# 1/angle of the second and third chunk of a rotor recurrence: GpSimd's power in place of VectorE's reciprocal

## The chip, the cores and the metric

One core of a Trainium2 chip runs the whole program in one launch. The metric is the device time of one execution in microseconds. The time before is the median of three runs.

## What is computed

The reference is a small two-layer network on 8 sequences of 192 tokens (64 image patches and 128 text tokens) with 192 channels. Layer 0 embeds patches and text, mixes the tokens in time with a recurrence of rotations, and sends them through a mixture of 8 experts (top 2). Layer 1 has linear attention and a second mixture of experts. The change is in the recurrence:

```python
def _rodrigues(b, v):                      # b, v: (B, 64, 3)
    theta = jnp.linalg.norm(b, axis=-1, keepdims=True)
    k = b / jnp.maximum(theta, 1e-08)
    c, s = jnp.cos(theta), jnp.sin(theta)
    return v * c + jnp.cross(k, v) * s + k * jnp.sum(k * v, -1, keepdims=True) * (1.0 - c)

def step(h, xs):                           # scanned over the 192 tokens
    b_t, d_t, u_t = xs
    h_new = d_t[:, None, None] * _rodrigues(b_t, h) + u_t
    return (h_new, h_new)
```

Each of the 192 steps applies a 3x3 matrix (decay times rotation) to a vector of 3 for each of 8 x 64 = 512 blocks and adds a vector of 3.

## The kernel before

The 512 blocks lie as 128 partitions x 4 columns (NCH), so all values of one kind for 64 steps (TCH) are a tile of 128 x 256 (U = 256). The 192 steps are three chunks of 64: chunk 0 (the patches), chunks 1 and 2 (the text); the prediction calls them chunks one, two and three. For each chunk the 3x4 matrices are built ahead of the steps, by a half-angle quaternion: squares of the three components, their sum, its root (the half angle, `S.th[:, 1]`), the angle reduced by turns, sine and cosine, 1/angle (`S.rk`), the vector part `S.v`, its products, and at last the matrix entries. Chunk one is built by VectorE. Chunks two and three are built while VectorE already makes steps:

- ScalarE: squares (L504), root (L512, `theta_of`), turns (L523 to L527, `turns_of`), sine and cosine (L538 to L544, `trig_of`, the first behind a table load), squares of the quaternion (L905, L910), copies of the assembled entries out of the banks (L1000, L1002, `keep_diagonal`; L1020, `keep_off`, behind whose last copy L1025 signals `m_ready`), copies of combined pairs (L1009, `keep_pairs`) and of states (L1036).
- GpSimd: sum of the squares (L498, L499, `theta2`), what is left of the angle (L689, L690, `angle_left`), the quaternion (L698 to L702, `quaternion`, with a wait for `rk_ready` ahead of L701), products (L707 to L710, `products`), and the products of neighbouring matrices (L724, `pair_terms`), so that from step 64 on VectorE needs one step for two tokens.
- TensorE: sums of those products in the banks (L2280 to L2302, `assemble`; L2260 and L2262, `pair_sums`), and the patches' states turned back to rows (L2312, `patches_back`).
- VectorE: the steps. One step is two products (L1402, `product`) and two sums (L1409, `total`), on halves of the blocks in turn. From step 64 on `pair_steps` takes blocks of 8 pairs, each after a wait for its copy (`pair_ready`). Between the second and third block VectorE adds the patches' states to the residual (L1452).

The order on each engine is written out by hand. On VectorE the reciprocals (L551, `recip_of`) of chunks two and three stand behind step 12 and step 30, by the table `RECIP_AT = (12, 30)` at L444. On GpSimd the calls stand in this order:

```python
theta2(G, pool, link, 1)
pool.wait_ge(ev_act, 5)
late = dec[:, U:]
G.tensor_scalar(late, late, 1.0, 0.0, ALU.add, ALU.max).then_inc(twice_ready, 1)
theta2(G, pool, link, 2)
angle_left(1)
quaternion(1)
products(1)
angle_left(2)
quaternion(2)
pair_terms(0)
pair_terms(1)
products(2)
```

On ScalarE `keep_diagonal(1)`, `trig_of(2)` and `keep_off(1)` follow one another, and the third copy of `keep_off(1)` has the squares L905 of chunk three ahead of it.

Of the kernel before, what the change touches and what calls it, by code (L numbers as in the profile page):

```python
# [29 lines left out]
ALU = mybir.AluOpType  # L30
# [3 lines left out]
P = 128  # L34
# [28 lines left out]
TCH = 64  # L63
# [39 lines left out]
def build(nc, x, out):  # L103
    ctx = ExitStack()
    with ctx:
        def sb(name, shape, dt=F32):
            return ctx.enter_context(nc.sbuf_tensor(name, shape, dt))

        def sem(name):
            return ctx.enter_context(nc.semaphore(name))  # L110
# [85 lines left out]
        idxs = sb("idxs", [P, 32], I32)  # L196
        idx2 = sb("idx2", [P, 32], I32)
        partb = sb("partb", [P, 1])
        gs = sb("gs", [P, 32])
        etf = sb("etf", [1, 2, 64])  # L200
        et = sb("et", [1, 64], I32)
# [24 lines left out]
        U = NCH * TCH  # L226
# [152 lines left out]
        rk_ready = sem("rk_ready"); turns_ready = sem("turns_ready"); y_ready = sem("y_ready")  # L379
# [61 lines left out]
        BIV_BANK, DEC_BANK, INJ_BANK = (6, 7, 0), 1, (4, 5, 6)  # L441


        RECIP_AT = (12, 30)  # L444


        XT_BASE = {1: 0, 2: NPAIR, 3: NPAIR + 2}

        def trio(i):
# [34 lines left out]
        def matrix(t):  # L484
            return Mt[:, t // 2, t % 2]
# [8 lines left out]
        def theta2(ns, eng, link, c):  # L494

            S = sets[c]
            eng.wait_ge(sq_ready, c + 1)
            link(ns.tensor_tensor(S.th[:, 0], S.sq[:, 0], S.sq[:, 1], ALU.add))  # L498
            ns.tensor_tensor(S.th[:, 0], S.th[:, 0], S.sq[:, 2], ALU.add).then_inc(th2_ready, 1)  # L499

# [7 lines left out]
        def theta_of(act, c):  # L508

            S = sets[c]  # L510
            act.wait_ge(th2_ready, c + 1)
            nc.scalar.activation(S.th[:, 1], S.th[:, 0], ACT.Sqrt, bias=con[:, C_TINY:C_TINY + 1]).then_inc(th_ready, 1)  # L512

# [5 lines left out]
        def turns_of(act, link, c):  # L519

            S = sets[c]
            act.wait_ge(th_ready, c + 1)
# [24 lines left out]
        def recip_of(dve, V, c):  # L547

            S = sets[c]
            dve.wait_ge(th_ready, c + 1)  # L550
            V.reciprocal(S.rk[:, 0], S.th[:, 1]).then_inc(rk_ready, 1)  # L551
# [113 lines left out]
        def _(pool):  # L665
            link = Chain(pool, pool_self)
# [12 lines left out]
            G = nc.gpsimd  # L679
# [5 lines left out]
            def angle_left(c):  # L685

                S = sets[c]
                pool.wait_ge(turns_ready, c)
                link(G.tensor_tensor(S.nn[:, 0], S.nn[:, 0], S.th[:, 1], ALU.add))  # L689
                G.tensor_tensor(S.yy[:, 0], S.nn[:, 0], S.nn[:, 1], ALU.add).then_inc(y_ready, 1)  # L690
# [21 lines left out]
            def pair_terms(b):  # L712
# [9 lines left out]
                for k in range(3):  # L722
# [3 lines left out]
                                            first[:, :, k:k + 1, :].to_broadcast(every),  # L726
                                            ALU.mult).then_inc(term_ready, 1)

            theta2(G, pool, link, 1)


# [2 lines left out]
# [8 lines that stand above are left out]
# [93 lines left out]
            for i in range(NBP):  # L835
                c = slice(3 * i, 3 * i + 3)
# [409 lines left out]
        def _(dve):  # L1246
            link = Chain(dve, dve_self)
            V = nc.vector
# [103 lines left out]
            S = setA  # L1352
# [42 lines left out]
            def product(t, entries, s, half):  # L1395

                ch = slice(2 * half, 2 * half + 2)
                if s:

                    dve.wait_ge(scan_self[half], 2 * s)  # L1400
                turn = entries[:, ch, :, 0:3]
                V.tensor_tensor(turn, turn, slot(t)[:, ch, 0:3].unsqueeze(2).to_broadcast([P, 2, 3, 3]),  # L1402
                                ALU.mult).then_inc(scan_self[half], 1)

            def total(t, entries, s, half):

                ch = slice(2 * half, 2 * half + 2)
                dve.wait_ge(scan_self[half], 2 * s + 1)
                V.tensor_reduce(slot(t)[:, ch, 0:3], entries[:, ch], AX, ALU.add).then_inc(scan_self[half], 1)  # L1409
# [15 lines left out]
            def steps(t0, n):  # L1425

                for t in range(t0, t0 + n):  # L1430
                    for half in range(2):
                        product(t, matrix(t), t, half)
                    if t % SLOTS == 0 and t >= 2 * SLOTS:

                        dve.wait_ge(hist_copied, t // SLOTS - 1)
                    for half in range(2):
                        total(t + 1, matrix(t), t, half)

            steps(0, RECIP_AT[0])
            recip_of(dve, V, 1)  # L1440
            steps(RECIP_AT[0], RECIP_AT[1] - RECIP_AT[0])
            recip_of(dve, V, 2)
            steps(RECIP_AT[1], TCH - RECIP_AT[1])
            dve.wait_ge(m_ready, 2)
            dve.wait_ge(ev_act, 8)
            pair_steps(0)
# [1191 lines left out]
```

## Time and profile before

| what | us |
|---|---|
| median of 3 runs | 429.56 |
| lowest and highest run | 426.29, 441.27 |
| the profiled execution, whole | 425.68 |
| its span | 423.9 |
| VectorE busy in the span | 280.5 (66%) |
| GpSimd busy in the span | 221.1 (52%) |
| TensorE (matmul) busy in the span | 399.2 (94%) |

The profile is of one execution. The span runs from its first to its last recorded instruction; 1.8 us of the execution lie around it. Engine names in the rows: PE is TensorE (PEld its weight loads), DVE is VectorE, ACT is ScalarE, POOL is GpSimd. Busy shares are averages over stages that have different limits. Much of TensorE's busy time is filler (L1931) that keeps its clock up. Spans on POOL are rough.

### The profile page before, as it was taken

The page shows a single profiled execution, that of the slowest core. Times are in us where ns is not written, and L with a number is a line of the kernel's source. Part 1 is how long each engine was busy: PE and PEld are TensorE (multiplying, and loading weights), DVE is VectorE, ACT ScalarE, POOL GpSimd, SP SyncE. Part 2 cuts the span into 40 slices and gives each one's busy share as a digit, 9 for nine tenths or more (in the row PEclk, how much of TensorE's full clock was granted, in tenths as well). Part 3 has the DMA queues.
Part 4 walks back from the last instruction along what each step waited for, and adds up shares of the span by engine and source line. Part 5 has one row for each costly group of instructions (what it writes and reads, how often), then busy time and mean ns, then how long its engine had stood idle before and what let it go on. Part 6 is the DMA issues. An engine that isn't in the chain of part 4 may idle for free.

```text
span 423.9 us, 11149 instructions
## 1 busy us (share of the span) xinstructions
PE 399.2 (94%) x3945; PEld 298.9 (71%) x3945; DVE 280.5 (66%) x1302; ACT 228.6 (54%) x420; POOL 221.1 (52%) x233
## 2 busy tenths in 40 slices
PE   8999999999898999999878999979999999999993
PEld 5653755666544666666434689539999999999993
DVE  6689999889985444444594468776565555656551
ACT  1287964470675666665155115575565666656560
POOL 5323779798037677774300003455566666566524
PEclk9899689999999999999899999999999999999998
DMA  8609300010052222221599997522333333333323
GB/s 243 115 12 264 75 0 2 2 37 2 10 166 71 69 79 76 76 80 55 161 245 221 222 220 219 163 53 65 48 64 55 59 54 58 49 66 56 47 21 36
DMA packets 38921, 38.29 MB, mean 90 GB/s; under 512 B 7667, under 2 KB 36129, under 8 KB 38853
## 3 DMA queue, kind: packets, MB, share of 16 engines
q1 hardware_dynamic: 27937, 22.85, 22.5%
q0 software_dynamic: 9024, 13.44, 16.8%
q10 hardware_dynamic: 1906, 1.30, 1.0%
q8 instruction: 32, 0.52, 0.5%
q14 instruction: 22, 0.18, 0.1%
HBM read 27.73 MB, written 10.53 MB: 90 GB/s over the span
## 4 chain that ended last, share of the span: by engine, by line
DMA 24%; PE 14%; issue 5%; DVE 4%; ACT 2%; POOL 1%; POOLq 1%; SPq 0%; DVEq 0%; ACTq 0%
DMA out<-a,idx 21%; PE bank L2497 2%; PE bank L2098 2%; DMA xn<-expert_rows 2%; PE bank L2386 1%; PE bank L2143 1%; DVE h L1759 1%; PE bank L2467 1%; POOL out L809 1%; PE bank L2418 1%; PE bank L2392 1%; PE bank L2440 1%; DMA reg<-xn_rows,idxs 1%; DMA expert_rows<-a,idx 1%; DVE st L1270 1%
## 5 line engine op out<-in xcount | busy, mean ns | idle before, releaser
L809 POOL DMA_INDIRECT out<-a,idx x31 | 50.6, 1632 | 46.4 <-DMA out<-a,idx 32.8
L789 POOL DMA_INDIRECT reg<-xn_rows,idxs x59 | 57.7, 978 | 25.3 <-issue 14.0
L2098 PE MATMUL bank<-reg,xT 64*128 64x128 f32 x1116 | 69.2, 275 | 0.2 <-DVE reg L1671 0.2
L2143 PE MATMUL bank<-reg 64*128 64x192 f32 x744 | 65.6, 323 | 0.0
L2098 PEld LDWEIGHTS bank<-reg,xT 64*128 64x128 f32 x1116 | 65.2, 188 | 0.4 <-DVE reg L1671 0.4
L2143 PEld LDWEIGHTS bank<-reg 64*128 64x128 f32 x744 | 60.0, 187 | 0.0
L1105 ACT ACTIVATE reg<-reg 128x1152 f32 x31 | 36.1, 1163 | 33.8 <-PE bank L2143 33.8
L1931 PE MATMUL bank<-con 128*128 128x512 bf16 x195 | 48.2, 397 | 0.0
L1700 DVE TENSOR_SCALAR a<-bank,gs 128x192 f32<-128x192 f32 x31 | 13.0, 418 | 53.3 <-PE bank L2143 53.3
L797 POOL DMA_INDIRECT expert_rows<-a,idx x28 | 27.6, 986 | 14.3 <-DVE a L1697 8.2
L1697 DVE COPY a<-bank 128x192 f32<-128x192 f32 x28 | 10.0, 357 | 36.2 <-PE bank L2136 36.2
L1931 PEld LDWEIGHTS bank<-con 128*128 128x128 bf16 x195 | 19.0, 103 | 21.0 <-issue 3.1
L2081 PE MATMUL bank<-reg,xTs 96*64 (+1 forms) x112 | 33.2, 419 | 0.0
L2084 PE MATMUL bank<-xT,xTs 96*64 96x288 f32 (+1 forms) x112 | 33.2, 419 | 0.0
L1671 DVE TENSOR_SCALAR reg<-bank,gb 128x128 f32<-128x128 f32 x93 | 32.3, 403 | 0.0
L1124 ACT ACTIVATE xT<-reg 97x576 f32 x28 | 19.1, 682 | 23.8 <-PE bank L2136 23.8
L2133 PE MATMUL bank<-reg 96*64 x168 | 31.9, 326 | 0.0
L2136 PE MATMUL bank<-xT,reg 96*64 96x192 f32 x168 | 31.9, 326 | 0.0
L838 POOL TENSOR_SCALAR onep<-rs 128x3 f32<-128x3 f32 x4 | 0.9, 230 | 53.3 <-DVE nm L1282 53.3
L2133 PEld LDWEIGHTS bank<-reg 96*64 96x64 f32 x168 | 22.7, 136 | 7.5
L1088 ACT ACTIVATE reg<-bank 128x384 f32<-128x384 f32 x31 | 15.2, 490 | 16.0 <-PE bank L2098 16.0
L2136 PEld LDWEIGHTS bank<-xT,reg 96*64 96x64 f32 x168 | 22.7, 136 | 0.0
(373 smaller groups left out, 871.6 us busy)
## 6 DMA issues: line engine op xcount, KB each, us to landing
reg<-in_w2b SPq DMA_DIRECT2D x8, 576.0 KB, 10.1
reg<-in_w1b SPq DMA_DIRECT2D x8, 288.0 KB, 9.9
reg<-in_w1a SPq DMA_DIRECT2D x8, 216.0 KB
reg<-in_w2a SPq DMA_DIRECT2D x8, 216.0 KB
reg<-in_w1b SPq DMA_DIRECT2D x8, 192.0 KB, 7.4
xn_rows<-xn SPq DMA_DIRECT2D x3, 384.0 KB, 2.8
reg<-in_patchT SPq DMA_DIRECT2D x2, 512.0 KB, 5.4
reg<-xn_rows,idxs POOLq DMA_INDIRECT x59
```

The source lines that it names most:

```text
L789: pool.indirect_dma_start(xs[:, i % RING, 0:(D, D2)[l]], None, xd[l], bass.IndirectOffsetOnAxis(ap=idxs[:, i:i + 1], axis=0)).then_inc(xs_ ...
L797: pool.indirect_dma_start(ybuf, bass.IndirectOffsetOnAxis(ap=idx2[:, i:i + 1], axis=0), ys[:, i % YRING, :], None).then_inc(scat[i % YRING ...
L809: pool.indirect_dma_start(out, bass.IndirectOffsetOnAxis(ap=idx2[:, i:i + 1], axis=0), ys[:, i % YRING, :], None, compute_op=ALU.add).then ...
L1105: nc.scalar.activation(w2r[:, p, :], w2b.rearrange("p e c n -> p (e c n)")[:, bass.ds(e * W2R, W2R)], ACT.Copy).then_inc(w2r_act, 1)
L1671: ins = V.tensor_scalar(dst[:, k], src[:, :, 64 * k:64 * k + 64], gb2[:, 0, k:k + 1], gb2[:, 1, k:k + 1], ALU.mult, ALU.add)
L1931: MM(bank[bk][:, :], con[:, 0:P // 2].bitcast(BF16), con[:, 0:2 * P].bitcast(BF16), start=True, stop=True)
L2081: MM(bank[2 + p][0:GR, 0:hid], xTs[0:r, p, k, 0:GR], w1v[0:r, bass.ds(e * (NK * hid) + k * hid, hid)], start=(k == 0), stop=(k == NK - 1))
L2084: ins = MM(bank[2 + p][GR:P, 0:hid], xTs[0:r, p, k, GR:P], w1u[0:r, i % 3, k * hid:(k + 1) * hid], start=(k == 0), stop=(k == NK - 1))
L2098: ins = MM(bank[2 + 2 * p + a][:, c * P:(c + 1) * P], w1r[rs, p, col:col + hc], xT64[rs, p, k, :], start=(c == 0 and k == 0), stop=(c == n ...
L2133: MM(bank[6 + p][0:GR, 0:D], hTs[0:r, p, c * P:c * P + GR], w2v[0:r, bass.ds(e * (nhc * D) + c * D, D)], start=(c == 0), stop=(c == nhc - 1))
L2136: ins = MM(bank[6 + p][GR:P, 0:D], hTs[0:r, p, c * P + GR:(c + 1) * P], w2u[0:r, i % 2, c * D:(c + 1) * D], start=(c == 0), stop=(c == nhc ...
L2143: ins = MM(bank[Y_BANKS[i == NT - 1][a]][:, 0:D], hT2[rs, p, c * P:(c + 1) * P], w2r[rs, p, c * D:(c + 1) * D], start=(c == 0), stop=(c == ...
```

## The change

GpSimd gets a tile `minus` of one column, set to -1.0 ahead of its first work on chunk two. In `angle_left`, ahead of the wait for the turns, it waits for the angle and raises it, element by element, to the power in that column; the result goes to `S.rk`, and the same semaphore as before is raised. VectorE's two reciprocals amid the steps, and the table of their places, are gone. VectorE's reciprocal of chunk one stays.

```diff
+        minus = sb("minus", [P, 1])
...
-        RECIP_AT = (12, 30)
...
             def angle_left(c):
 
                 S = sets[c]
+                pool.wait_ge(th_ready, c + 1)
+                G.tensor_tensor(S.rk[:, 0], S.th[:, 1], minus[:, 0:1].to_broadcast([P, U]), ALU.pow).then_inc(rk_ready, 1)
                 pool.wait_ge(turns_ready, c)
                 link(G.tensor_tensor(S.nn[:, 0], S.nn[:, 0], S.th[:, 1], ALU.add))
                 G.tensor_tensor(S.yy[:, 0], S.nn[:, 0], S.nn[:, 1], ALU.add).then_inc(y_ready, 1)
...
+            link(G.memset(minus[:, :], -1.0))
             theta2(G, pool, link, 1)
...
-            steps(0, RECIP_AT[0])
-            recip_of(dve, V, 1)
-            steps(RECIP_AT[0], RECIP_AT[1] - RECIP_AT[0])
-            recip_of(dve, V, 2)
-            steps(RECIP_AT[1], TCH - RECIP_AT[1])
+            steps(0, TCH)
```

GpSimd's order before, from the sum of chunk three's squares to the quaternion of chunk two (`reg` and `a` are the regions that hold the chunks' buffers):

```order
L498 TENSOR_TENSOR reg<-reg 128x256
L499 TENSOR_TENSOR reg<-reg 128x256
L689 TENSOR_TENSOR a<-a,reg 128x256
L690 TENSOR_TENSOR a<-a 128x256
L698 TENSOR_TENSOR reg<-reg 128x256
```

The same place now (lines ahead of `angle_left` have moved up by two):

```order
L496 TENSOR_TENSOR reg<-reg 128x256
L497 TENSOR_TENSOR reg<-reg 128x256
L687 TENSOR_TENSOR reg<-reg,minus 128x256
L689 TENSOR_TENSOR a<-a,reg 128x256
L690 TENSOR_TENSOR a<-a 128x256
L698 TENSOR_TENSOR reg<-reg 128x256
```

The power stands between the sum of the squares and the two additions. GpSimd's order before, from the products of chunk two to the quaternion of chunk three:

```order
L707 TENSOR_TENSOR a<-a 128x512
L708 TENSOR_TENSOR a<-a 128x256
L710 TENSOR_TENSOR a<-a,reg 128x768
L689 TENSOR_TENSOR reg<-reg 128x256
L690 TENSOR_TENSOR reg<-reg 128x256
```

The same place now:

```order
L707 TENSOR_TENSOR a<-a 128x512
L708 TENSOR_TENSOR a<-a 128x256
L710 TENSOR_TENSOR a<-a,reg 128x768
L687 TENSOR_TENSOR reg<-reg,minus 128x256
L689 TENSOR_TENSOR reg<-reg 128x256
L690 TENSOR_TENSOR reg<-reg 128x256
```

The second power stands between the products of chunk two and the additions of chunk three. The rest of GpSimd's order, and that of TensorE and ScalarE, is as before.

## Rows read from the trace of the kernel before

**Rows 1.** Timeline of VectorE: start us, us, instruction, [idle before, releaser].

```profile
30.39 0.43 DVE L1364 TENSOR_TENSOR reg<-reg 128x256 f32<-128x256 f32 x1
...
45.79 0.27 DVE L1409 TENSOR_REDUCE bank<-reg 128x6 f32<-128x24 f32 x2
45.97 1.74 DVE L551 RECIPROCAL reg<-reg 128x256 f32<-128x256 f32 x1
47.63 0.19 DVE L1402 TENSOR_TENSOR reg<-reg,bank 128x18 f32<-128x18 f32 x2
...
70.79 0.27 DVE L1409 TENSOR_REDUCE bank<-reg 128x6 f32<-128x24 f32 x2
71.01 0.26 DVE L1402 TENSOR_TENSOR reg<-reg,bank 128x18 f32<-128x18 f32 x2
71.22 0.27 DVE L1409 TENSOR_REDUCE bank<-reg 128x6 f32<-128x24 f32 x2
71.54 0.26 DVE L1402 TENSOR_TENSOR a<-a,bank 128x18 f32<-128x18 f32 x2
...
78.99 1.34 DVE L1452 TENSOR_TENSOR h<-h,bank 128x384 f32<-128x384 f32 x2 [0.39 <-PE bank L2312]
```

**Rows 2.** Timeline of TensorE's matmuls, chunks two and three and the first pairs.

```profile
44.05 5.18 PE L2237 MATMUL bank<-rw,xT 96*128 96x8 f32 x32
...
50.53 1.03 PE L1931 MATMUL bank<-con 128*128 128x512 bf16 x2
...
62.42 0.59 PE L2302 MATMUL bank<-a,reg 128*128 128x256 f32 x2
64.21 1.12 PE L2280 MATMUL bank<-reg 128*128 128x512 f32 x2 [1.20 <-ACTq L1025]
...
70.12 0.50 PE L2262 MATMUL bank<-reg,con 128*128 128x96 f32 x2
...
78.06 1.53 PE L2312 MATMUL bank<-con,reg 128*64 128x128 f32 x24
```

**Rows 3.** Timeline of ScalarE, from the table load for the sine on.

```profile
46.26 1.28 ACT L538 ACT_TABLE_LOAD   x1
47.55 0.42 ACT L538 ACTIVATE reg<-a 128x256 f32<-128x256 f32 x1
...
59.22 0.42 ACT L538 ACTIVATE reg<-reg 128x256 f32<-128x256 f32 x1
...
62.21 0.42 ACT L905 ACTIVATE reg<-reg 128x256 f32<-128x256 f32 x1
63.05 1.07 ACT L1020 ACTIVATE reg<-bank 128x512 f32<-128x512 f32 x1 [0.42 <-PE bank L2302]
...
70.66 0.49 ACT L1009 ACTIVATE a<-bank 128x384 f32<-128x384 f32 x1 [0.73 <-PE bank L2262]
```

**Rows 4.** Timeline of GpSimd, work on chunks two and three.

```profile
38.62 2.25 POOL L498 TENSOR_TENSOR reg<-reg 128x256 f32<-128x256 f32 x1 [9.55 <-ACT reg L504]
...
41.65 1.94 POOL L734 TENSOR_SCALAR reg<-reg 128x512 f32<-128x512 f32 x1
...
45.85 0.72 POOL L690 TENSOR_TENSOR a<-a 128x256 f32<-128x256 f32 x1
...
53.09 1.27 POOL L707 TENSOR_TENSOR a<-a 128x512 f32<-128x512 f32 x1
...
57.57 0.72 POOL L690 TENSOR_TENSOR reg<-reg 128x256 f32<-128x256 f32 x1
```

**Rows 5.** Windows of TensorE: length us, busy us (count), granted clock, DMA share, GB/s.

```profile
46.00:56.00 10.00, 10.00 (x31) 0.50 0.00 1
63.00:64.20 1.20, 0.02 (x1) 1.00 0.00 0
64.21:78.06 13.85, 13.85 (x46) 1.00 0.01 2
```

**Rows 6.** Window of VectorE in the last pair steps, with the same columns.

```profile
87.60:107.00 19.40, 19.25 (x165) 1.00 0.06 22
```

## The prediction

> **What bounds the kernel now.** The change touches the recurrence alone, about 41 to 107 us of a span of 423.9 us, so I read that stage engine by engine. The timeline of VectorE comes first: from its first step it runs steps back to back, and the two reciprocals that the change removes stand between them. The reader should look for two things there: what one reciprocal costs, and where VectorE next has to wait [rows 1]. A reciprocal holds up the step behind it: a sum starts at 45.79, the next product at 47.63, 1.84 us later, where two steps without one between them follow at 0.22 us (sum at 70.79, product at 71.01). That is 1.62 us; the second, of chunk three, is alike. Together 3.2 us of VectorE's time.
>
> VectorE is not the bound behind them, though. Its plain steps end at 71.5 us, and the next product, of the pair matrices, comes at 71.54, 0.32 us behind the last sum and so 0.1 late; at 78.99 it has waited 0.39 us for TensorE's L2312 [rows 1]. Going back from there: L2312 starts at 78.06 on a TensorE that is busy for all of the 13.85 us since 64.21 [rows 5], where its chunk-three assembly began after 1.20 us of waiting for ScalarE's L1025, which signals that the chunk-two matrices are complete [rows 2]. The last of those copies runs at 63.05 on ScalarE, behind the sine and cosine of chunk three, which begin at 59.22 [rows 3]. The first pair block comes out of the same chain: TensorE's L2262 at 70.12, ScalarE's copy L1009 at 70.66 to 71.15, VectorE at 71.54 [rows 1 to 3]. So what sets the end of this stage is the chain GpSimd, ScalarE, TensorE, ScalarE, and VectorE arrives just in time for it.
>
> **The change, part by part.** *Removed: two reciprocals, 3.2 us of VectorE.* I cost this gain at nothing. VectorE would reach the pair blocks at 68.3 instead of 71.5 us and wait there for a block that is copied by 71.15, then for L2312, which TensorE's unbroken run from 64.21 sets and not VectorE [rows 5]. Bounds: 0 if that chain stands, -3.2 us if VectorE after all set it.
>
> *Added: a memset and a semaphore wait.* The memset of one column falls into GpSimd's 9.6 us of idle time before L498 [rows 4]: nothing. The wait for the angle is met by then: GpSimd found the turns ready when it came to L689, and they are made from that angle. Nothing.
>
> *Added: two powers on GpSimd, each put ahead of two additions (L689, L690) that the sine of its chunk waits for.* Everything behind them on GpSimd's queue moves by their length: the additions, the quaternion, the products, the pair terms. Call one power's length t.
>
> Slack, chunk two: L690 ends at 45.85 + 0.72 = 46.57 us, but the sine starts at 47.55, because ScalarE is loading its table until 47.54 [rows 3, 4]. About 0.9 us of a power is hidden there. Chunk three: L690 ends at 58.29, its sine starts at 59.22, again 0.9 us [rows 3, 4]. Behind it ScalarE's third copy waits 0.42 us for TensorE [rows 3], which is hidden as well. TensorE's chunk-two work moves later too, but by one power at most, and its last matmul for that copy ends at 63.0 us [rows 2]; ScalarE, which has two powers ahead of it, comes to it later still. Sum: the delay of the chain is 2t - 0.9 - 0.9 - 0.4 = 2t - 2.2 us, and not below 0. Without the cover (table load, earlier copies) it would be 2t.
>
> *What is t?* No row shows a power. The lower bound is a plain GpSimd tensor_tensor of this size: L690 takes 0.72 us [rows 4]. That power would be hidden whole. For the upper bound I take a logarithm, a product and an exponential as 29 separate operations, each a whole pass at 0.72 us: 20.9 us. Between them I go by the nearest rows in which GpSimd does one more operation on a column: L734, with an addition and a maximum, takes 1.94 us on 512 columns, L707, with one multiplication, 1.27 [rows 4]. The second operation thus costs about 0.67 us on 512 columns, 0.335 on 256. With 20 operations (an estimate: some eight for a logarithm, eight for an exponential, four for the product and the exponent's bits) t = 0.72 + 19 x 0.335 = 7.1 us. I take that, because operations on values that stay in registers are nearer to the second operation of L734 than to a pass of their own. The ends kept for the range are 0.72 and 20.9.
>
> The GPSIMD Engine Reference of the Trainium skill (section 3.1, Elementwise) speaks both for and against it: GpSimd needs some 2.6 cycles for an element with two inputs, and loops of three operations or more run at about three operations a cycle. By it 20 operations would be 6.7 cycles at 1.2 GHz, an estimate of 1.4 us for 256 columns, and the sum would be about +0.6 us. The same page's section 7 (Performance pitfalls) gives 4 cycles an operation for a chain in which each needs the one before, which would make an estimate of 17 us and a sum of +32. L734 against L707 lies between the two.
>
> *TensorE's clock.* It stood at 0.50, the lower level of 1.2 GHz, from 46 to 56 us, after matmuls of 8 columns (L2237) from 44 us on [rows 2, 5]; through the idle 63.0 to 64.2 us it stayed at 1.00 [rows 5]. With long powers TensorE idles several microseconds ahead of chunk three. If the clock falls there, and takes as long to come back as it did from L1931 at 50.53 to 56 us [rows 2, 5], 5.5 us run at half speed and 2.75 us are lost. Bounds 0 and 2.75; I take 0, since the one idle stretch of this stage left it alone.
>
> *Propagation.* From 87.6 to 107 us VectorE is busy for 19.25 of 19.4 us [rows 6], with the pair steps and what opens the routing behind them; a delay at 71.54 and 78.99 is carried on whole.
>
> Sum: 2 x 7.1 - 2.2 = +12.0 us, nothing off for the reciprocals. The profiled execution took 425.7 us; it would take 437.7. The median of the three runs, 429.56, stands 3.9 us above the profiled execution; on it the forecast is 429.56 + 12.0 = 441.6 us, 2.8% slower. Two per cent are 8.6 us, about what a measurement of this kernel can tell from no change; t decides it from (8.6 + 2.2) / 2 = 5.4 us on.
>
> **Rivals.** *1. The power is nearly a plain pass*, at most two further operations behind the first: t from 0.72 to 0.72 + 2 x 0.335 = 1.4 us. The delay is at most 2 x 1.4 - 2.2 = 0.6 us: 429.6 to 430.2. For it: an operation of this size takes GpSimd 0.72 us beside VectorE's steps. Against: L734 shows that a second operation is not free. The packed loop of the page named above (the Trainium skill's GPSIMD Engine Reference, section 3.1) would put the time here.
>
> *2. The power costs GpSimd what a reciprocal costs VectorE, in the ratio to a plain operation.* The reciprocal takes 1.74 us, a plain tensor_tensor on the same columns 0.43 [rows 1], four times. t = 4.05 x 0.72 = 2.9 us, delay 3.6, time 433.2. This is the rival on the other side, not slower: its place is GpSimd's queue ahead of L689, its price 2t - 2.2, and it holds as long as t stays below 5.4 us. For it: both make 1/angle of the same columns. Against: a reciprocal is one fixed function, a power has to treat any exponent.
>
> *3. VectorE is the bound*, and its 3.2 us come back: 426.4 us. It needs a power below 0.9 us, and that L2312 does not wait for TensorE's queue. Against it are the unbroken row of matmuls from 64.21 us and the 0.39 us that VectorE already waits.
>
> *4. The power runs in sequence, a pass or more an operation* (t from 21 us): 2 x 20.9 - 2.2 + 2.75 = +42.4, about 472 us and more. For it: no row shows GpSimd doing anything of the kind fast.
>
> **How the numbers follow.** Chances: my forecast (t of 5.4 to 21 us, 438 to 472 us) 0.38; rival 1 0.17; rival 2, with t of 1.4 to 5.4 us, 0.27; rival 3 0.02; rival 4, beyond 472 us, 0.15; 0.01 for a gain that I don't see. Slower by over 2%: 0.38 + 0.15 = 0.53. Within 2%: 0.17 + 0.27 + 0.02 = 0.46, as 426.4 is within 2% too. Faster: 0.01. The range runs from 428 us (no delay, with the scatter of the runs) to 472: it leaves out rivals 3 and 4. The likeliest case alone has 438 to 472.
>
> **What would show it.** In the changed kernel's profile: GpSimd's two new rows on 256 columns, whose length I put at 7.1 us each; no reciprocal between VectorE's steps; the sine of chunk two later by t - 0.9 and of chunk three by 2t - 1.8; a wait of VectorE at the first pair block of about 12 + 3.2 us; the granted clock between. The forecast is wrong if the power takes below 5.4 us, if the sine's delay doesn't reach the first pair block whole, or if VectorE's time goes down by the reciprocals' 3.2 us.

## The result, and the profile after

Ten runs of each kernel, in turn, gave a median of 510.2 us after the change and 427.58 before. The changed kernel is slower, by a ratio of 1.196 with a 95% interval of 1.191 to 1.201. The ratio leaves out the few runs that came out over 1.5% above the fastest of their kernel, so it is not the quotient of the two medians. The profiled execution has a span of 505.7 us against 423.9, so 81.8 us more. The forecast was 441.6 us with a range up to 472; the loss is 83 us instead of 12.

The first thing to read is the profile's page of the changed kernel, its costliest groups (line, engine, operation, shapes, count, then busy us and mean ns, idle time before). The powers stand at the very top:

```profile
L687 POOL TENSOR_TENSOR reg<-reg,minus 128x256 f32<-128x256 f32 x2 | 82.3, 41148 | 0.0
```

One power takes 41.15 us, 57 times the 0.72 us of an addition of the same size [rows 4], and the two together 82.3 us, within half a microsecond of what the span has grown by. That alone does not show that they cause it: work on an engine that isn't the bottleneck costs nothing. The timelines show how it gets to the end. GpSimd after the change (start us, us, instruction, idle before and releaser), with no idle time ahead of either power; both are followed at once by the additions of their chunk:

```profile
37.43 2.23 POOL L496 TENSOR_TENSOR reg<-reg 128x256 f32<-128x256 f32 x1 [9.54 <-ACT reg L502]
...
43.85 41.16 POOL L687 TENSOR_TENSOR reg<-reg,minus 128x256 f32<-128x256 f32 x1
85.01 0.71 POOL L689 TENSOR_TENSOR a<-a,reg 128x256 f32<-128x256 f32 x1
85.80 0.72 POOL L690 TENSOR_TENSOR a<-a 128x256 f32<-128x256 f32 x1
...
95.75 41.13 POOL L687 TENSOR_TENSOR reg<-reg,minus 128x256 f32<-128x256 f32 x1
136.85 0.72 POOL L689 TENSOR_TENSOR reg<-reg 128x256 f32<-128x256 f32 x1
```

ScalarE's sines of chunks two and three, which answer to 47.55 and 59.22 us in [rows 3]:

```profile
45.06 1.28 ACT L536 ACT_TABLE_LOAD   x1
86.55 0.42 ACT L536 ACTIVATE reg<-a 128x256 f32<-128x256 f32 x1 [40.21 <-POOL a L690]
...
138.41 0.42 ACT L536 ACTIVATE reg<-reg 128x256 f32<-128x256 f32 x1 [40.76 <-POOL reg L690]
```

TensorE's assembly of chunk three, the first pair sums behind it, and the patches' states turned back, L2312 in the kernel before [rows 2]:

```profile
142.76 2.08 PE L2277 MATMUL bank<-reg 128*128 128x512 f32 x2 [41.52 <-ACTq L1026]
...
148.31 2.10 PE L2257 MATMUL bank<-reg,con 128*128 128x384 f32 x6
...
158.12 1.53 PE L2309 MATMUL bank<-con,reg 128*64 128x128 f32 x24
```

And VectorE, the last plain step and the first pair step:

```profile
66.90 0.27 DVE L1410 TENSOR_REDUCE bank<-reg 128x6 f32<-128x24 f32 x2
151.48 0.26 DVE L1403 TENSOR_TENSOR a<-a,bank 128x18 f32<-128x18 f32 x2 [84.30 <-ACT a L1010]
```

To compare the two kernels, the starts must be set off against each other: the first GpSimd operation on chunk two began at 38.62 us before [rows 4] and at 37.43 now, 1.19 earlier for reasons ahead of the change. From it the sine of chunk two is 40.2 us late (86.55 - 47.55 + 1.19), the sine of chunk three 80.4, the first pair step 81.1 and L2309, before L2312, 81.25. VectorE saved its two reciprocals: its plain steps end at 67.2 us instead of 71.5, 3.1 us sooner from the common start. It spends that waiting, as the 84.30 us are the 81.1 of delay and those 3.1. From L2309 to the end of the span the two kernels differ by 1.7 us (505.7 - 158.12 against 423.9 - 78.06).

Nor does it matter to the power what VectorE does beside it: the first one takes 41.16 us while VectorE makes steps until 67.2 us, the second 41.13 us while VectorE stands still.

### The profile page after: what moved, and what is told of

It reads as the page before. It is cut to its first block and busy times, and to the rows that moved or that the text cites. A ratio compares the mean times of both kernels' runs of the same rounds, so it can differ in the third digit from the quotient of the medians.

```text
span 505.7 us, 11151 instructions
## 1 busy us (share of the span) xinstructions
PE 399.9 (79%) x3945; PEld 297.9 (59%) x3945; DVE 277.5 (55%) x1300; ACT 228.8 (45%) x420; POOL 303.4 (60%) x236
## 5 line engine op out<-in xcount | busy, mean ns | idle before, releaser
L687 POOL TENSOR_TENSOR reg<-reg,minus 128x256 f32<-128x256 f32 x2 | 82.3, 41148 | 0.0
L2277 PE MATMUL bank<-reg 128*128 128x512 f32 (+1 forms) x8 | 5.8, 820 | 82.3 <-ACTq L1026 41.5
L1403 DVE TENSOR_TENSOR a<-a,bank 128x18 f32<-128x18 f32 x96 | 12.4, 171 | 85.0 <-ACT a L1010 84.9
L2277 PEld LDWEIGHTS bank<-reg 128*128 128x128 f32 x8 | 2.2, 306 | 85.5 <-ACTq L1026 41.9
L1928 PE MATMUL bank<-con 128*128 128x512 bf16 x195 | 46.9, 389 | 0.0
```

The lines of the kernel that those rows point to most:

```text
L687: G.tensor_tensor(S.rk[:, 0], S.th[:, 1], minus[:, 0:1].to_broadcast([P, U]), ALU.pow).then_inc(rk_ready, 1)
L1928: MM(bank[bk][:, :], con[:, 0:P // 2].bitcast(BF16), con[:, 0:2 * P].bitcast(BF16), start=True, stop=True)
```

## The experiments

I name the end of the stage by the start of the matmul L2312 (its number moves with the edits), counted from the first GpSimd operation on chunk two: 78.06 - 38.62 = 39.44 us before. "Delay" below is that distance less 39.44. Each delay is from one profiled execution. The whole times of single runs scatter too much for this: in some of the profiled runs, those of `mult_ten`, `ten_filled` and `pow_two` among them, TensorE's clock was at its lower level over the first expert tiles, after the stage, and some microseconds went there.

**A power by itself: `measure`.** The kernel before, with ten timed operations on GpSimd behind everything else that it does, and ahead of them the filling of their inputs (the expectation below counts eleven). The cut leaves out the filling and the other seven calls:

```diff
             expert_dma(1)
+            def timed(p, n, q, op, ones=False):
+                base = con[0:p, C_ONE:C_ONE + 1].to_broadcast([p, n]) if ones else mq[0:p, 0:n]
+                link(nc.gpsimd.tensor_tensor(mo[0:p, 0:n], base, me[0:p, q:q + 1].to_broadcast([p, n]), op))
+            timed(P, 256, 0, ALU.mult)
+            timed(P, 256, 0, ALU.pow)
+            timed(P, 128, 0, ALU.pow)
...
```

> The kernel before, with eleven timed GpSimd operations put behind all its other GpSimd work, each waiting for the one before; the operations write a scratch tile and the output is untouched. Order: a multiplication on 128x256, powers of minus one on 128x256, 128x128, 128x512, 16x256 and 1x256, powers of 2, 0.5 and 1 on 128x256, and minus one with a base of ones. Theory A (element after element within a core, nothing shared): about 41 us on 256 columns, 20.6 on 128, 82 on 512; 41 on 16 partitions; and on one partition a sixteenth, 2.6 us, if the 16 partitions of a core are taken in turn. Theory B (one pass per column for all partitions, but a long chain of operations): 41 us on one partition as on 128. Theory C (a fixed cost, as of code being fetched): 128 and 512 columns take nearly the same as 256. If the routine looks at the exponent, the power of 1 or 2 is short; if it looks at the base, the base of ones is. The multiplication: 0.72 us.

GpSimd's groups in that stretch, with shapes kept apart (five on 128x256 are the multiplication and four powers):

```profile
L870 POOL TENSOR_TENSOR mo<-mq,me 128x256 f32<-128x256 f32 x5 | 165.1, 33025 | 0.4
L870 POOL TENSOR_TENSOR mo<-mq,me 128x512 f32<-128x512 f32 x1 | 81.9, 81915 | 0.1
L870 POOL TENSOR_TENSOR mo<-con,me 128x256 f32<-128x256 f32 x1 | 41.1, 41115 | 0.1
L870 POOL TENSOR_TENSOR mo<-mq,me 16x256 f32<-16x256 f32 x1 | 41.1, 41105 | 0.1
L870 POOL TENSOR_TENSOR mo<-mq,me 1x256 f32<-1x256 f32 x1 | 41.1, 41105 | 0.1
L870 POOL TENSOR_TENSOR mo<-mq,me 128x128 f32<-128x128 f32 x1 | 20.7, 20720 | 0.1
```

The reader is to see the right-hand numbers against the shapes. 128, 256 and 512 columns take 20.72, 41.12 and 81.92 us: (81.92 - 20.72) / 384 = 159.4 ns a column and 0.3 us for the instruction. So theory C falls. One partition takes as long as 16 or 128, so the form of theory A in which partitions that are not there would save time falls too, and B stands as far as it was tried: the time goes by the columns and not by the partitions. A routine that went through absent partitions as well would look the same; that was not tried. The multiplication, 0.61 us, is the shortest of its line, so the four powers of minus one, 2, 0.5 and 1 share 165.1 - 0.61 = 164.5 us, 41.12 each, and a base of ones takes 41.12 as well: none of the exponents and bases tried matters. No other engine works in this stretch, and a power takes as long as beside VectorE's steps (41.16). What fills the 159 ns was not tried.

**The place without the length: `mult_one` and `mult_ten`.** The power's place is kept, its length is not. In one kernel a multiplication stands there, in the other ten:

```diff
-                G.tensor_tensor(S.rk[:, 0], S.th[:, 1], minus[:, 0:1].to_broadcast([P, U]), ALU.pow).then_inc(rk_ready, 1)
+                for _ in range(9):                       # mult_ten only
+                    link(G.tensor_tensor(S.rk[:, 0], S.th[:, 1], minus[:, 0:1].to_broadcast([P, U]), ALU.mult))
+                G.tensor_tensor(S.rk[:, 0], S.th[:, 1], minus[:, 0:1].to_broadcast([P, U]), ALU.mult).then_inc(rk_ready, 1)
```

> The changed kernel with a multiplication by minus one in place of the power, so 1/angle is left out of chunks two and three and the output differs. t is then 0.72 us. Theory (VectorE is not the bound; delay 2t - 2.2, not below 0): the same time as before, ratio 0.999 to 1.001, VectorE waits about 3 us at the first pair block, whose start stays within 0.3 us of before. Rival (VectorE is the bound): 3.2 us less, ratio 0.9925.

Measured: a ratio of 1.001, interval 0.998 to 1.004, which leaves no room for the rival's 0.9925. The reciprocals are gone, GpSimd has 0.6 us more twice, and the time is the same. VectorE in that kernel, the end of its plain steps and the two waits behind them:

```profile
66.99 0.27 DVE L1410 TENSOR_REDUCE bank<-reg 128x6 f32<-128x24 f32 x2
69.32 0.26 DVE L1403 TENSOR_TENSOR a<-a,bank 128x18 f32<-128x18 f32 x2 [2.06 <-ACT a L1010]
...
77.58 1.33 DVE L1449 TENSOR_TENSOR h<-h,bank 128x384 f32<-128x384 f32 x2 [1.21 <-PE bank L2309]
```

It waits 2.06 us at the first pair and 1.21 instead of 0.39 at the patches [rows 1], 2.9 of the 3.2 us saved. The delay at L2309 is 76.66 - 37.53 - 39.44 = -0.3 us. The first pair came 1.1 us sooner than before, more than the 0.3 that I had expected, and at L2309 all but 0.3 us of that is gone again. The trace shows where, in ScalarE's first copy of chunk two (L1000 before), the sine of chunk three, GpSimd's last products of chunk three, and the TensorE work that needs them:

```profile
55.55 1.08 ACT L1001 ACTIVATE reg<-bank 128x512 f32<-128x512 f32 x1 [2.25 <-PE bank L2281]
...
57.80 0.42 ACT L536 ACTIVATE reg<-reg 128x256 f32<-128x256 f32 x1 [0.71 <-POOL reg L690]
...
70.30 1.80 POOL L710 TENSOR_TENSOR reg<-reg 128x768 f32<-128x768 f32 x1
...
72.16 0.70 PE L2299 MATMUL bank<-reg 128*128 128x256 f32 x2 [0.43 <-POOL reg L710]
```

The same copy, products and TensorE work in the kernel before:

```profile
57.89 1.09 ACT L1000 ACTIVATE reg<-bank 128x512 f32<-128x512 f32 x1 [3.48 <-PE bank L2284]
...
71.70 1.81 POOL L710 TENSOR_TENSOR reg<-reg 128x768 f32<-128x768 f32 x1
...
73.60 0.66 PE L2302 MATMUL bank<-reg 128*128 128x256 f32 x2
```

TensorE's assembly of chunk two was done sooner in this run, so ScalarE's copy started 18.0 us after the common start instead of 19.3; the sine of chunk three then waited for GpSimd's L690 alone, and TensorE began chunk three 0.9 us sooner. TensorE's clock was back at 1.00 sooner in this run, which would make the assembly early, but that link was not tried. At L2309 another wait ends last: TensorE stands 0.43 us for GpSimd's products of chunk three. In the kernel before these ended at 73.51 us and TensorE took them up at 73.60, so TensorE's queue and GpSimd's arrive there almost together. From the common start the products end 0.3 us sooner here, as L2309 comes.

> The changed kernel with ten multiplications one behind the other in place of each power (1/angle left out of chunks two and three). t is then about 10 x 0.75 = 7.5 us, near the 7.1 that the prediction took for the power. Theory: delay 2 x 7.5 - 2.2 = 12.8 us, ratio 1.030, and up to 1.036 if TensorE's clock falls ahead of chunk three. Rival (the delay of chunk two is taken up by chunk three's wait): one t less, 5.3 us, ratio 1.012.

Measured: a ratio of 1.033, interval 1.026 to 1.040, from three of its five runs. GpSimd's ten multiplications, the additions behind them, and the ten of chunk three:

```profile
45.09 6.15 POOL L688 TENSOR_TENSOR reg<-reg,minus 128x256 f32<-128x256 f32 x9
51.32 0.61 POOL L689 TENSOR_TENSOR reg<-reg,minus 128x256 f32<-128x256 f32 x1
51.89 0.72 POOL L691 TENSOR_TENSOR a<-a,reg 128x256 f32<-128x256 f32 x1
...
62.66 6.14 POOL L688 TENSOR_TENSOR reg<-reg,minus 128x256 f32<-128x256 f32 x9
```

t is 51.89 - 45.09 = 6.8 us here, so 2t - 2.2 = 11.4. The delay at the end of the stage is 91.66 - 38.70 - 39.44 = 13.5 us. The 2.1 us between the two are looked for in TensorE's clock. Windows of TensorE (length, busy, granted clock), the gap ahead of chunk three and the assembly behind it up to the first pair sums:

```profile
66.80:75.30 8.50, 0.53 (x3) 0.70 0.00 1
75.36:81.86 6.50, 6.50 (x13) 0.61 0.00 0
```

The same work took 3.98 us before, from 64.21 to 68.19, within a stretch at 1.00 [rows 5]. TensorE stood still for 8.0 of the 8.5 us, its clock fell in that gap, and the assembly took 2.5 us more.

**The clock alone: `ten_filled`.** The ten multiplications again, with fillers in TensorE's gap:

```diff
             assemble(1)
+            keep_busy(34, 1)
             assemble(2)
```

> The kernel with ten multiplications in place of each power (1/angle left out of chunks two and three), and 34 filler matmuls (128x512, bf16, into a bank that nothing uses then) on TensorE between the assembly of chunk two and that of chunk three, in the 8 us in which it idled. Theory (of the 14 us that the ten multiplications cost, 2.5 are TensorE's clock, which stood at 0.50 from 70 to 80 us): the clock stays at 1.00, the assembly of chunk three takes 4.0 instead of 6.5 us up to the first pair sums, and the loss falls to the chain's 2t - 2.2 = 11.4 us, ratio 1.027. Rival (the clock costs nothing, as GpSimd's pair terms come later anyway): 1.033 as without the fillers.

The fillers, the assembly of chunk three, the first pair sums and L2311 (L2312 before):

```profile
66.97 7.50 PE L1930 MATMUL bank<-con 128*128 128x512 bf16 x33
74.31 1.02 PE L2279 MATMUL bank<-reg 128*128 128x512 f32 x2
...
78.18 2.10 PE L2259 MATMUL bank<-reg,con 128*128 128x384 f32 x6
...
84.11 0.70 PE L2301 MATMUL bank<-reg 128*128 128x256 f32 x2 [0.36 <-POOL reg L712]
...
88.62 1.53 PE L2311 MATMUL bank<-con,reg 128*64 128x128 f32 x24
```

```profile
66.97:74.31 7.34, 7.29 (x34) 1.00 0.00 1
74.31:78.18 3.87, 3.87 (x13) 1.00 0.00 0
155.00:170.00 15.00, 15.00 (x96) 0.50 0.13 41
```

Through the stage the theory holds: clock 1.00, assembly 3.87 us, delay 88.62 - 37.50 - 39.44 = 11.7 us where 2t - 2.2 gives 11.4. 1.8 of the 13.5 us are gone, not the 2.5 of the assembly alone, because TensorE now stands 0.36 us for GpSimd's products of chunk three at 84.11: with the clock held up, GpSimd's queue ends last, as in `mult_one`. The whole time does not show the gain. Its ratio, 1.052 with an interval of 1.037 to 1.067, from two of four runs, is above the one without fillers; in the profiled run the clock stood at 0.50 from 155 to 170 us, over the first expert tiles, with TensorE busy throughout (last window). Why it fell there was not tried, so for the whole kernel this run is inconclusive.

**One power at a time: `pow_three` and `pow_two`.** In the first, chunk two keeps VectorE's reciprocal, in the second chunk three does:

```diff
-                pool.wait_ge(th_ready, c + 1)
-                G.tensor_tensor(S.rk[:, 0], S.th[:, 1], minus[:, 0:1].to_broadcast([P, U]), ALU.pow).then_inc(rk_ready, 1)
+                if c == 2:                                # pow_two: if c == 1
+                    pool.wait_ge(rk_ready, 2)             # pow_two: th_ready, c + 1
+                    G.tensor_tensor(S.rk[:, 0], S.th[:, 1], minus[:, 0:1].to_broadcast([P, U]), ALU.pow).then_inc(rk_ready, 1)
...
-            steps(0, TCH)
+            steps(0, 12)                                  # pow_two: 30
+            dve.wait_ge(rk_ready, 2)                      # pow_two only
+            recip_of(dve, V, 1)                           # pow_two: 2
+            steps(12, TCH - 12)                           # pow_two: 30
```

Power and reciprocal raise the same semaphore, so the one of chunk three is made to wait for the one of chunk two.

> Chunk three alone by the power, chunk two by VectorE's reciprocal behind step 12. Theory: t - 0.9 - 0.4 = 39.8 us, and about 1.5 for TensorE's clock: 467 to 469 us, half of the changed kernel's loss. Rival (a cost of the first power, paid once): the whole loss less a little, 500 us and more, or nearly none.

> Chunk two alone by the power, chunk three by VectorE's reciprocal behind step 30. Theory: the sine of chunk two comes t - 0.9 = 40.2 us later; TensorE takes its work up with less loss than that, and the sine of chunk three and L2312 come 39.4 us later; no clock loss ahead of chunk three, as TensorE has no long gap there. 466 us. Rival (the two losses are not independent, a power's delay is taken up by the next chunk's waits): clearly under 460 us.

L2312 in `pow_three`, then in `pow_two` (as L2313):

```profile
119.32 1.53 PE L2312 MATMUL bank<-con,reg 128*64 128x128 f32 x24
```

```profile
116.26 1.53 PE L2313 MATMUL bank<-con,reg 128*64 128x128 f32 x24
```

Delays: 119.32 - 38.74 - 39.44 = 41.1 us for chunk three alone, 116.26 - 37.48 - 39.44 = 39.3 for chunk two alone, against 39.8 and 1.5 for the clock, and 39.4, expected. In `pow_two` VectorE's reciprocal stands for the power, in the midst of the steps:

```profile
85.10 1.75 DVE L549 RECIPROCAL reg<-reg 128x256 f32<-128x256 f32 x1 [32.47 <-POOL reg L688]
```

That wait costs the stage nothing, as VectorE is done with its plain steps in time to wait another 8.2 us for the first pair's copy. The sum of the two delays, some 80.5 us, is the 81.25 of both powers but for 0.8. So the two powers are paid one after the other and once each; a cost of the first power only, and a delay that the next chunk would absorb, are both excluded. The whole times, 469.74 and 473.32 us, are single runs; the second is 7 us above what was expected. Its stage is not where that arose; its clock was 0.62 from 165.5 to 182.5 us, over the first expert tiles.

**Another place: `pow_behind`.** The power stands behind the two additions, where only the quaternion is queued behind it:

```diff
-                pool.wait_ge(th_ready, c + 1)
-                G.tensor_tensor(S.rk[:, 0], S.th[:, 1], minus[:, 0:1].to_broadcast([P, U]), ALU.pow).then_inc(rk_ready, 1)
...
                 G.tensor_tensor(S.yy[:, 0], S.nn[:, 0], S.nn[:, 1], ALU.add).then_inc(y_ready, 1)
+                G.tensor_tensor(S.rk[:, 0], S.th[:, 1], minus[:, 0:1].to_broadcast([P, U]), ALU.pow).then_inc(rk_ready, 1)
```

> The changed kernel with each power moved behind the two additions of its chunk, so that the sine no longer waits for it, only the quaternion does, behind it on GpSimd's queue. Theory (the length counts, not the place): GpSimd no longer idles for the sine, which took 1.4 us a chunk, and nothing else is won: 2 x 1.4 = 2.8 us less than the changed kernel up to L2312 (whose start was 158.1 us), some 507 us in all. Rival (it is the place ahead of the sine that costs): most of the 80 us come back.

GpSimd from the additions of chunk two to its quaternion; the idle time ahead of the quaternion, 2.3 us before and 1.4 in the changed kernel, is gone:

```profile
44.59 0.72 POOL L688 TENSOR_TENSOR a<-a 128x256 f32<-128x256 f32 x1
45.27 41.16 POOL L689 TENSOR_TENSOR reg<-reg,minus 128x256 f32<-128x256 f32 x1
86.43 0.71 POOL L697 TENSOR_TENSOR reg<-reg 128x256 f32<-128x256 f32 x1
```

The delay is 154.37 - 37.40 - 39.44 = 77.5 us, 3.7 less than in the changed kernel where 2.8 were expected; the run took 503.66 us. From the common start GpSimd's products of chunk three end 77.5 us later than before here (149.81 us) and 80.4 later in the changed kernel (152.70 us): the 2.8 of idle time are there, and the other 0.9 is what TensorE, with its clock fallen, was behind these products in the changed kernel. The place is worth some 4 us, the length 77. That no other place on GpSimd's queue hides a power of 41 us was not tried; its idle times between the calls of this stage, 2.3 us at most before, speak against it.

## Why the prediction was wrong

**The step that failed is "What is t?".** The prediction took 7.1 us for a power, from 20 operations at the 0.335 us that a second operation cost in L734. It is 41.15. The upper bound of 20.9 us, 29 whole passes, was no bound either: it rested on a guess of how many operations a power is. Whether the number of operations or the price of one was too low stays open, as no run looks inside the power. With that bound went the top of the range, 472 us. Of the cases it was rival 4, "t from 21 us", that came true in its length, with a chance of 0.15 and a time left open upwards. That the power goes in whole passes, as that rival says, is not shown. That the kernel came out slower, as forecast, needed no more than a t above 5.4 us and says nothing for the 7.1. In the trace there was no row near: the nearest, a second simple operation on a column, cost 1.3 ns a column, and the power costs 159. The GPSIMD Engine Reference of the Trainium skill (sections 3.1 and 7), weighed in the prediction, led there to estimates of 1.4 us for a packed loop and 17 for a chain of dependent operations, each for 20 operations. `measure` shows 41.12 on 256 columns, above both, and the measurement decides.

**Removed reciprocals: worth nothing, as forecast.** `mult_one` shows it: without them and with a cheap operation in the power's place the ratio is 1.001, and VectorE waits for what it saved.

**The chain, 2t - 2.2: right within 1.2 us, with one link left out.** With the measured t it gives 2 x 41.15 - 2.2 = 80.1 us for the change; measured 81.25. For t = 6.8 it gives 11.4; measured 11.7 once the clock is held up. Slack by slack: the sine of chunk two came 40.2 us late (t - 0.9 is 40.25), that of chunk three 80.4 (2t - 1.8 is 80.5). The link left out is GpSimd's own queue: L2312 also stands behind GpSimd's products of chunk three, which ScalarE's 0.4 us of slack does not help, so that they come 2t - 1.8 late. That is 80.5 for the change (80.4 measured) and 11.8 in `ten_filled` (11.7). The other 0.9 us of the 81.25 is what TensorE, whose clock had fallen, came behind these products. Had a power taken 7 us, the forecast of 12 would have been short mostly by the clock, as `mult_ten` shows with 13.5.

**TensorE's clock: the bounds were right, the value taken was not.** I took 0 of 0 to 2.75 us. The assembly of chunk three ran from 142.76 to 148.31 us, 5.55 us instead of 3.98, so 1.6 were lost in the changed kernel, 0.9 of them at L2309; in the ten multiplications it was 2.5 in the assembly and 1.8 of delay that the fillers brought back. The idle 1.2 us that I went by was too short a stretch to speak for gaps of 8 or 41.

**Propagation: right.** The 81.25 us of delay at the end of the stage are all there at the end of the span, with 1.7 us more that arose on the way. `mult_one`, which has no power, shows 1.5 us more behind L2309 too (424.0 - 76.66 against 345.84), so these belong to no power; what they are was not looked into.

**The rivals.** 1 and 2 (a power near a plain pass, or of a reciprocal's cost) are excluded by its row, 3 (VectorE the bound) by `mult_one`.

## What to carry to other kernels

An operation that no row shows has no bound in the rows of simpler operations; time it alone, behind the kernel's other work, before it goes on the path. Here a run with a few spare instructions would have told 41 us from 0.7. And look for what the freed engine waits for next: 3.2 us taken off VectorE were worth nothing, since the first pair was due from another chain within 0.1 us.

## What the runs showed of the hardware

A power on GpSimd (tensor_tensor, f32) took 0.3 us and 159.4 ns a column on 128 to 512 columns (`measure`). On 256 columns it took the same 41.1 us on 1, 16 and 128 partitions, for exponents of -1, 2, 0.5 and 1, and with VectorE at work or idle; a multiplication there took 0.61 us. TensorE's granted clock fell from 1.00 to 0.50, the lower level, in the gap of 8.5 us of `mult_ten`, in 8.0 of which TensorE was idle, and stayed at 1.00 when fillers took 7.3 of it.
